# Two weighted sums behind even quads, feed-forward pieces behind odd ones, and reordered stage ends in a decoder layer

**Trace summary.** One profiled execution on the slowest core, in us unless ns is written; L12 is line 12 of the kernel. 1 busy time (PEld: TensorE's weight loads), 2 busy tenths in 40 slices (PEclk: granted clock), 3 DMA queues, 4 the chain that ended last, 5 costly groups with the idle time before them and its releaser, 6 DMA issues.

```text
span 1563.1 us, 19984 instructions
## 1 busy us (share of the span) xinstructions
PE 1425.0 (91%) x7824; PEld 724.1 (46%) x7824; DVE 1010.6 (65%) x1540; ACT 879.6 (56%) x928; POOL 639.3 (41%) x334
## 2 busy tenths in 40 slices
PE   7898998799899999989899999989899999979978
PEld 5562222477542333467552233367662233347736
DVE  2248999667457788667647778657637778756521
ACT  4448999423458777623257877732337877743210
POOL 1008889200048768310027768610007767711010
PEclk9998999899999999999999999999999999999989
DMA  5720000000300000100110000010030000000010
GB/s 163 253 92 1 1 1 1 2 0 1 123 1 1 1 1 15 43 0 1 58 66 1 1 1 14 1 42 1 8 115 1 0 1 14 1 16 0 1 57 27
DMA packets 37362, 44.10 MB, mean 28 GB/s; under 512 B 5549, under 2 KB 34561, under 8 KB 37249
## 3 DMA queue, kind: packets, MB, share of 16 engines
q1 hardware_dynamic: 37249, 42.60, 8.5%
HBM read 28.31 MB, written 14.29 MB: 27 GB/s over the span
## 4 chain that ended last, share of the span: by engine, by line
PE 72%; ACT 9%; issue 7%; DVE 6%; POOL 4%; DMA 1%; SPq 0%; ACTq 0%; POOLq 0%; DVEq 0%
PE PS L1173 13%; PE PS L1286 10%; PE PS L1187 9%; PE PS L1258 9%; PE PS L1123 7%; PE PS L1146 7%; ACT arena_t L480 4%; PE PS L1072 4%; POOL arena_t L363 3%; PE PS L1183 2%; PE PS L1110 2%; PE PS L1200 2%; PE PS L1081 2%; PE PS L1272 2%; PE PS L1100 2%
## 5 line engine op out<-in xcount | busy, mean ns | idle before, releaser
L363 POOL TENSOR_TENSOR arena_t<-arena_t 128x1024 f32<-128x1024 f32 x256 | 550.4, 2153 | 386.9 <-DVE arena_t L806 384.2
L488 ACT ACTIVATE arena_t<-arena_t 128x2048 f32<-128x2048 f32 x256 | 488.5, 1912 | 4.1 <-POOL arena_t L363 2.3
L806 DVE TENSOR_SCALAR arena_t<-PS 128x1024 f32<-128x1024 f32 x256 | 311.0, 1215 | 22.1 <-PE PS L1173 22.1
L1173 PE MATMUL PS<-kq 18*128 18x512 f32 x2048 | 293.8, 643 | 27.6 <-ACT arena_t L480 13.4
L1187 PE MATMUL PS<-arena_t,v_aug 128*32 128x512 f32 x2048 | 272.8, 606 | 2.9 <-ACT arena_t L488 2.8
L480 ACT ACTIVATE arena_t<-PS 128x512 f32<-128x512 f32 (+1 forms) x256 | 180.1, 703 | 168.2 <-PE PS L1173 168.2
L804 DVE TENSOR_SCALAR arena_t<-PS 128x512 f32<-128x512 f32 x192 | 131.3, 684 | 122.5 <-PE PS L1173 121.8
L1173 PEld LDWEIGHTS PS<-kq 18*128 18x128 f32 x2048 | 81.1, 183 | 212.1 <-ACT arena_t L480 153.3
L1286 PE MATMUL PS<-arena_m,arena_a 128*128 128x256 f32 (+1 forms) x640 | 153.0, 398 | 4.2 <-ACT arena_a L548 4.2
L1258 PE MATMUL PS<-arena_m,xT 128*128 128x308 f32 x512 | 142.2, 431 | 13.7 <-issue 7.8
L548 ACT ACTIVATE arena_a<-PS 128x512 f32<-128x512 f32 (+1 forms) x96 | 46.9, 523 | 173.0 <-PE PS L1272 171.9
(11 more groups left out here) (108 smaller groups left out, 1272.6 us busy)
## 6 DMA issues: line engine op xcount, KB each, us to landing
arena_w<-in_L_ffn_W_dram SPq DMA_DIRECT2D x8, 1024.0 KB, 8.3
m_cols_dram<-kq SPq DMA_DIRECT2D x8, 616.0 KB, 6.6
n_rows_dram<-kq SPq DMA_DIRECT2D x16, 308.0 KB
arena_m<-m_cols_dram SPq DMA_DIRECT2D x4, 1232.0 KB, 5.5
arena_m<-n_rows_dram SPq DMA_DIRECT2D x4, 1152.0 KB, 8.3
x<-in_x_dram SPq DMA_DIRECT2D x4, 1024.0 KB, 6.8
out_dram<-x SPq DMA_DIRECT2D x8, 512.0 KB, 3.1
arena_a<-in_L_xattn_Wq_dram SPq DMA_DIRECT2D x1, 1024.0 KB, 10.7
```

Of the source, the lines that this page charges most:

```text
L363: pool.tensor_tensor(zt, zt, zt, ALU.mult).then_inc(sem["z_sq_pair"], 1)
L488: act.activation(root[:, q % NBUF, :], root[:, q % NBUF, :], ACT.Sqrt, bias=-1.0).then_inc(sem["rooted"], 1)
L806: dve.tensor_scalar(root[:, q % NBUF, 2 * QW:4 * QW], PS[:, pair_bank(q):pair_bank(q) + 2, :].rearrange("p j q -> p (j q)"), 0.0, 1.0, ALU ...
L1173: mm = pe.matmul(PS[:, bank, :], kT[j * S:j * S + NF, g, kt * P:(kt + 1) * P], qT[j * S:j * S + NF, g, qh * QW:(qh + 1) * QW], start=True, ...
```

**Starting point.**

| | before |
|---|---|
| time, median of 3 runs | 1563.38 us (1560.63 to 1564.72) |
| the profiled execution: time, span | 1564.93 us, 1563.1 us |
| mean granted TensorE clock | 0.973 |
| TensorE busy | 1425.0 us (91%) |
| VectorE busy | 1010.6 us (65%) |
| ScalarE busy | 879.6 us (56%) |
| GpSimd busy | 639.3 us (41%) |
| chain that ended last | TensorE 72%, ScalarE 9%, issue 7%, VectorE 6%, GpSimd 4% |

**Reference program.**

```python
def attn(x, wq, wk, wv, wo):              # 16 heads of 16
    q, k, v = split(x @ wq.T), split(x @ wk.T), split(x @ wv.T)
    diff_sq = maximum(|q|^2 + |k|^2 - 2 q.k, 0)
    denom = maximum((1 - |q|^2) * (1 - |k|^2), 1e-6)
    distance = arccosh(maximum(1 + 2 * diff_sq / denom, 1))
    return merge(softmax(-distance) @ v) @ wo.T
def xattn(x, ctx):                        # 16 heads of 64, 77 keys
    return merge(softmax(q @ k.T / 8) @ v) @ Wo + bo
def ffn(x):                               # 8 experts, 256 -> 1024 -> 256
    e = argmax(mean(x, axis=1) @ Wr + br)
    return relu(x @ W1[e] + b1[e]) @ W2[e] + b2[e]
x = x + attn(layernorm(x)); x = x + xattn(layernorm(x), ctx); x = x + ffn(layernorm(x))
```

**Change tried.** In the quads, sums are issued in pairs behind even quads instead of one behind each, and the two feed-forward pieces of a pair of quads, like the output projections and the turns of x, move behind odd quads. At the stage ends: the front's transposes use banks 0, 1, 4 and 5; the third norm is done in two parts (6 and 2 tiles) into the area of W2; features of the next front are made between its products; products for Gm come after the batch's first instruction and partly behind the branch on the flag, whose arms are exchanged; b1 is loaded first and W1 in two parts; the last batch turns x before its last product with Nb, waits for the feed-forward activations one by one, and stores its last tile by itself.

```diff
+        x_hat3 = arena_w[:, CT * FF:CT * FF + T * C].rearrange("p (t c) -> p t c", t=T)
...
+        EARLY = T - 2
+        LN3_TILES = (slice(0, EARLY), slice(EARLY, T))
+        W1_FIRST = 2
...
-        Y_AT = (28, 32, 36, 44, 52, 56, 60)
-        O_AT = 42
-        TURN_AT = 50
+        Y_AT = (29, 33, 37, 41, 49, 57, 61)
+        O_AT = (45, 47)
+        TURN_AT = (53, 55)
+        NORM_AT = 49
...
         def hidden_slots(q):
-            return (2 * q, 2 * q + 1) if q < 4 else (q + 4, q + 5) if q < 28 and q % 2 == 0 else ()
+            return (2 * q, 2 * q + 1) if q < 4 else (q + 3, q + 4) if q < 28 and q % 2 else ()
+
+        def sums_behind(q):
+            if q >= QUADS:
+                return (q - LAG,)
+            return (q - LAG, q - LAG + 1) if q >= LAG and q % 2 == 0 else ()
...
-                sp.dma_start(W1_sb, W1[bass.ds(e, 1)].rearrange("a (c p) f -> p (a c) f", p=P)).then_inc(sem["w1_in"], 16)
-                sp.dma_start(b1_rows[:, :], b1[bass.ds(e, 1)].rearrange("a (f p) -> (a f) p", p=P)).then_inc(sem["w1_in"], 16)
+                sp.dma_start(b1_rows[:, :], b1[bass.ds(e, 1)].rearrange("a (f p) -> (a f) p", p=P)).then_inc(sem["b1_in"], 16)
+                first = W1_FIRST * P
+                sp.dma_start(W1_sb[:, :, 0:first], W1[bass.ds(e, 1), :, 0:first]
+                             .rearrange("a (c p) f -> p (a c) f", p=P)).then_inc(sem["w1_first_in"], 16)
+                sp.dma_start(W1_sb[:, :, first:FF], W1[bass.ds(e, 1), :, first:FF]
+                             .rearrange("a (c p) f -> p (a c) f", p=P)).then_inc(sem["w1_in"], 16)
...
-            store_out(B - 1)
-            sp.wait_ge(stored, 32 * B)
+            store_out(B - 1, (0, TH, T - 1, T))
+            sp.wait_ge(stored, 32 * B + 16)
...
# VectorE, stage end
+                def norm_third(i):
+                    tiles = LN3_TILES[i]
+                    norm_scale("std", 2 + i, 0, tiles.start, tiles.stop, b)
+                    for t in range(tiles.start, tiles.stop):
+                        norm_tile(xb, "xhat", 0, t, x_hat3)
+
+                def sum_third(i):
+                    tiles = LN3_TILES[i]
+                    after(dve, "xt", TH + tiles.stop // 2, b)
+                    dve.tensor_reduce(xsum[:, i, :], xT[:, :, tiles.start * P:tiles.stop * P], AX, ALU.add
+                                      ).then_inc(sem["xs"], 1)
...
-                for half in range(2):
-                    after(dve, "xt", TH + 2 * (half + 1), b)
-                    dve.tensor_reduce(xsum[:, half, :], xT[:, :, half * N // 2:(half + 1) * N // 2], AX, ALU.add
-                                      ).then_inc(sem["xs"], 1)
+                    front_features(b + 1, range(1))
+                for i in range(2):
+                    sum_third(i)
+                if b + 1 < B:
+                    front_features(b + 1, range(1, 2))
                 after(dve, "rsc", 1, b)
...
                 if b + 1 < B:
-                    front_features(b + 1)
+                    front_features(b + 1, range(2, TH))
+                    front_flag(b + 1)
                     front_gm(b + 1)
...
# TensorE, quads
+                front_gmat(b, range(2))
                 fast = load_flag(pe, b)
-                with pe.If(fast == 1):
-                    for q in range(QUADS + LAG):
-                        if q < QUADS:
-                            scores(q)
-                        if q >= LAG:
-                            weigh(q - LAG)
-                        if q < QUADS:
-                            beside(q)
-                        elif b:
-                            y_beside(b - 1, T - 1, q - QUADS)
-                with pe.Else():
+                with pe.If(fast == 0):
+                    front_gmat(b, range(2, G))
...
+                with pe.Else():
+                    front_gmat(b, range(2, G))
+                    for q in range(QUADS + LAG):
+                        if q < QUADS:
+                            scores(q)
+                        for i in sums_behind(q):
+                            weigh(i)
+                        if q < QUADS:
+                            beside(q)
+                        elif b:
+                            y_beside(b - 1, T - 1, q - QUADS)
...
# TensorE, stage end
-                x_weigh(T - 1)
-                after(pe, "pt_out", 3 * T, b)
                 if b + 1 < B:
+                    x_weigh(T - 1)
                     front_transposes(b + 1)
                     front_qk(b + 1, range(1))
-
-                for p in range(TH):
-                    transpose_x(1, p, b)
-                if b + 1 < B:
-                    front_qk(b + 1, range(1, 2))
+                    for p in range(TH):
+                        transpose_x(1, p, b)
+                    front_qk(b + 1, range(1, 3))
+                else:
+                    for p in range(TH - 1):
+                        transpose_x(1, p, b)
+                    x_weigh(T - 1)
+                    transpose_x(1, TH - 1, b)
                 after(pe, "xs", 2, b)
...
                 if b + 1 < B:
-                    front_qk(b + 1, range(2, TH))
+                    front_qk(b + 1, range(3, TH))
                     front_v(b + 1)
                     front_turns(b + 1)
-                    front_gmat(b + 1)
...
-            hidden_done(B - 1)
+            after(pe, "w2_in", PER["w2_in"], B - 1)
             for t in range(T):
                 if t >= 2:
                     after(pe, "y_res", t - 1, B - 1)
+                if t == TH:
+                    after(pe, "h_dve", FT, B - 1)
                 for part in range(4):
+                    if t == 0:
+                        after(pe, "h_act", 2 * part + 2, B - 1)
                     y_part(B - 1, t, part, y_place(t, True))
```

More of the change, by code:

```diff
@@ L158, in o_place, with tr_place, front_tr_place @@
             return PS[:, 6 if p == 2 else 7, :]
-        def tr_place(i, p):
-            return PS[:, (7, 7, 4, 5)[p] if i == 0 else p % 2, :].rearrange("p (c n) -> p c n", c=CT)
-        Y_AT = (28, 32, 36, 44, 52, 56, 60)
-        O_AT = 42
-        TURN_AT = 50
-        YQ = len(Y_AT)
-        def hidden_slots(q):
-            return (2 * q, 2 * q + 1) if q < 4 else (q + 4, q + 5) if q < 28 and q % 2 == 0 else ()
+        def tr_place(i, p, last):
+            bank = (7, 7, 4, 5)[p] if i == 0 else p if last else (0, 1, 6, 7)[p]
+            return PS[:, bank, :].rearrange("p (c n) -> p c n", c=CT)
+        def front_tr_place(p):
+            return PS[:, (0, 1, 4, 5)[p], :].rearrange("p (c n) -> p c n", c=CT)
+        EARLY = T - 2
[5 more added lines that the diff above has]
+        NORM_AT = 49
+        def hidden_slots(q):
+            return (2 * q, 2 * q + 1) if q < 4 else (q + 3, q + 4) if q < 28 and q % 2 else ()
[3 more added lines that the diff above has]
+            return (q - LAG, q - LAG + 1) if q >= LAG and q % 2 == 0 else ()
         def y_slots(q):
@@ L278, in _, with store_out @@
                 sp.wait_ge(stage_stored[st], 16 * stored_in(st, len(CHUNKS)))
-            def store_out(b):
-                for half in range(2):
[L282 to L285, removed]
+            def store_out(b, bounds):
+                for t0, t1 in zip(bounds, bounds[1:]):
+                    after(sp, "y_res", t1, b)
+                    sp.dma_start(out[b].rearrange("(t p) c -> p t c", p=P)[:, t0:t1],
+                                 X[b % 2][:, t0:t1, :]).then_inc(stored, 16)
             for b in range(B):
@@ L296, in _ @@
                 if b:
-                    store_out(b - 1)
+                    store_out(b - 1, (0, TH, T))
                     sp.wait_ge(stored, 32 * b)
@@ L365, in batch @@
                             add_b2(b - 1, (q - 8) // 2)
-                        if O_AT + 3 <= q < O_AT + 7:
-                            norm_tile(q - O_AT - 3)
+                        if NORM_AT <= q < NORM_AT + TH:
+                            norm_tile(q - NORM_AT)
                 with pool.Else():
@@ L516, in beside @@
                                 hidden_out(b - 1, s // 2, PS[:, 7, :])
-                    if q == O_AT + 2:
+                    if q == O_AT[1] + 1:
                         layer_norm_std(0, slice(0, TH), b)
-                    if TURN_AT <= q < TURN_AT + 2:
-                        xT_out(0, q - TURN_AT, b)
+                    if q in TURN_AT:
+                        xT_out(0, TURN_AT.index(q), b)
                 fast = load_flag(act, b)
@@ L556, in batch @@
                 x_exp(0)
-                layer_norm_std(1, slice(TH, T), b)
                 for t in range(1, T + 1):
-                    if t == T and b + 1 < B:
-                        front_std(b + 1)
+                    if t == 2:
+                        layer_norm_std(1, slice(TH, T), b)
+                    if t == T:
+                        if b + 1 < B:
+                            front_std(b + 1)
+                        layer_norm_std(2, LN3_TILES[0], b)
                     if t >= 3:
```

(69 more changed lines are left out.)

39 lines of the change are left out of this document (19 added, 20 removed).

**Estimate beforehand.** The prediction took ScalarE to pace batch 0's quads and TensorE to be nearly always busy in batches 1 to 3's. It summed 1563.4 + 16 - 9 - 19.5 - 4.5 = 1546.4 us, range 1536 to 1558 us.

**Effect.** New time over old: 0.9604, so faster.

The changed kernel takes 1503.49 us (median of 4 runs, 1499.89 to 1507.79) against 1564.05 us for the kernel before in the same runs: a ratio of 0.9604 with a 95% interval of 0.9551 to 0.9656. It is faster by 61 us, more than three times what was forecast.

What follows compares the result with a forecast made beforehand.

Steps and rivals of the forecast that it cites:

- the quads of batches 1 to 3: Self-attention quads after batch 0: both gaps hold 2 us of TensorE work, little idle time to remove; -3 us each, -9 us.
- Batch 0: Its quads: ScalarE paces, scores wait for their readers; +21 us, about 5 us returned by projections and turns, +16 us.
- The stage ends: Three stage ends: earlier pair 0 features remove nearly all the routing wait and low-clock loss; 6.5 us each, -19.5 us.
- The last stage end: Last batch's end: earlier, split load cuts the 6.63 us bias wait, with split norm and shorter last store; -4.5 us.

**Why the prediction was wrong.**

The forecast was 1546 us with 1536 to 1558; the kernel takes 1503.5 (ratio 0.9604 to the kernel before). The direction was right, the size was not: 17 us forecast, 61 measured. The main cause is a move in cross-attention for which the forecast had no term; made alone in the kernel before, it took off 28.5 us.

**The step that failed first: a part of the change was left out.** The sum had no term at all for cross-attention, where the trace is 28.7 us shorter. The move puts one ScalarE instruction, and one VectorE sum with it, in another place. Before, ScalarE took the root for the second half of a norm ahead of the eviction of turned probabilities. It stood there 6.87 us for statistics that VectorE made only after its next softmax step, and TensorE waited 4.53 us for the eviction and then ran its next 20 products in 7.03 us instead of 4.56, partly at 1.2 GHz. The change takes the root one tile later, and VectorE makes the sum of that tile's softmax ahead of scaling the norm. With that move undone in the changed kernel the time rose from 1503.5 to 1524.1 us; with that move alone in the kernel before it fell from 1566.3 to 1537.7 us (ratio 0.9815, 0.9784 to 0.9846). So 21 to 28 of the 61 us are this move, the largest net part.

The table load beside that root costs 1.28 us in the trace before and after alike. The Trainium skill, "ScalarE: Activation LUTs", What ACT_TABLE_LOAD costs, gives about 1.283 us for the load itself, and the trace agrees. It adds a drain of about 1.38 us to each switch of the table; here no such gap stands beside the load: after the change it runs from 663.01 to 664.29 us, behind an instruction that ends at 662.99, and the root starts at 664.30. Before, the load was not what TensorE waited for, since it ended at 664.8 us and the root started at 671.66.

**The step that was mis-sized: the quads of batches 1 to 3.** A quad is a step of self-attention with four heads, 128 keys and 512 queries. The prediction took 3 us from each batch, reasoning that TensorE was idle only 5.9 of 199 us there. They lost 10 us each (9 where only the quads' order was put back, 214.7 us against 205.7). In batch 1 that order took TensorE's idle time from 5.9 to 2.1 us, about as forecast, and its busy time from 208.8 to 203.6 us, for the same number of products. The busy part was missed by treating busy time as fixed. Two quads hold five changes between scores, sums and feed-forward products before and four after. A kernel with equally even gaps but six changes had no waits between these products, and took 1527.5 us: it was idle only 1.3 us in these quads but busy 212.8, and two quads needed 6.24 us instead of 5.91. So a change of kind costs about 0.16 us (0.33 / 2) with these shapes. The gain has two parts of like size: evener gaps, and sums issued in pairs.

The Trainium skill, "TensorEngine Tiling (Array Packing)", Key Properties, says that a switch of the tiling mode drains TensorE. The three kinds here have shapes of 18 x 128, 128 x 32 and 128 x 128, and a cost of 0.16 us without a wait agrees with that in kind; no run here parts a drain from other costs of a change.

**Batch 0: the mechanism held, its 16 us partly by luck.** It was forecast that batch 0 has nothing to fill the gap behind odd quads, that scores there wait for the square, and that this costs 21 us, of which 5 return where output projections and turns fill odd gaps. The stage takes 188.5 us against 172.5 where the old order was put back: 16 us. With the single change that batch 0 has one group of sums behind each quad again, the kernel took 1484.7 us, 18.8 less. But eight quads take 21.3 us instead of 19.6, and not the 22.2 that were forecast, since two groups of sums take 1.85 us and not 2.0 and the waits are a little shorter. Eight times 1.7 are 14 us before anything returns; slow stretches at a low clock add to that. Two errors cancelled, and in other executions the stage took more.

What the forecast did not have is the clock there. TensorE's granted clock over batch 0's quads was 0.96 with single sums, and 0.94 and 0.89 in two executions with the changed order (188.5 and 196.6 us; two more lie between). So the quads' order as a whole, +16 to +24 in batch 0 and -27 in the others, is worth little: with all of it undone the kernel took 1508.7 us, 5 more, and the intervals of the two ratios overlap. Whether the new order in all four batches gains anything is not settled by these runs; kept in batches 1 to 3 alone, it gave the fastest kernel, 1484.7 us.

**The stage ends were nearly right in size.** 6.5 us were forecast for each, from a wait of 4.12 us behind the routing and 2.7 us of low clock. Both are gone except 1.37 us, but the stage is shorter by only 5.3, 5.3 and 4.0 us (in the third, the products behind the stop that is told next took 5.23 us instead of 3.81). The program branches on a flag at a batch's start, and with its two arms exchanged TensorE stops 2.4 us there, between the products for Gm; the forecast had no term for it. With the arms in the old order the stretch from the front's first query/key products to the next scores is 43.0 us, against 45.6 after and 49.9 before, and the kernel took 1497.6 us, 6 less, with intervals that overlap. That the earlier features removed the wait behind the routing is read from the traces; no run undid that move. The last stage end was forecast at -4.5 us and gave -6.2, mostly because its wait for b1 fell from 6.63 to 3.09 us; that the rest comes from the norm in two parts was not tested.

**The account.** The two profiled executions lie 65 us apart: cross-attention -28.7, quads -17.5 (+13.4 in batch 0, -30.9 in the others), stage ends -14.6, last end -6.2, start and rest +2.0. The move of the norm's root gives most of the first by runs (20.6 where undone, 28.5 where made alone). Of the quads' 17.5 us the order gives 11 in these traces, but 5 in medians. The other 6 most likely belong to the exchanged arms: before, TensorE stopped 0.9 to 2.6 us where the arms join again, ahead of the first scores of cross-attention, and with the exchanged arms and the old order of quads the stages took 172.5 and three times 214.7 us, against 175.1, 215.9, 215.8 and 216.1 before. The higher clock behind the join is part of cross-attention's gain: in batch 0 its first scores took 6.08 us before and 4.41 after. As a whole the exchanged arms likely did not pay, since the kernel with the old arms took 6 us less.

**What to carry to other kernels.**

Read every hunk of a diff against every engine's order: the largest net part here was a move of one ScalarE instruction and one VectorE sum, in a stage that the title does not speak of. It was visible in the trace before as a long idle time of an engine in front of a tiny instruction (0.20 us of work behind 6.87 us of waiting) with another engine's products waiting behind that. Put an instruction whose input comes late behind work that is ready. TensorE's busy time is not a floor: where small products of different shapes alternate, grouping equal ones took 2.5% off it here (208.8 to 203.6 us), but a group that leaves another gap empty costs that again, and it should be used only in stages that have work for the gap.

**What the runs showed of the hardware that was not expected.**

- A change between kinds of float32 products (18 x 128, 128 x 32 and 128 x 128 weights) costs TensorE about 0.16 us without any wait in the trace: 5.91 us for two quads with four changes, 6.24 with six. Issued in pairs, groups of sums save about 0.13 us (1.99 against 1.86) and feed-forward pieces 0.20 (2.11 against 1.91).
- The granted clock over a stage of many short waits differs between executions of one order: 0.94, 0.93, 0.90 and 0.89 over batch 0's quads, 188.5 to 196.6 us, while the fuller order held 0.96. In the changed kernel's trace TensorE waited 0.86 and 1.14 us in turn ahead of every second quad's scores from 132 to 162 us; then, at 162.16 us, a pair of sums took 3.41 us instead of 1.92, and the granted clock from 162 to 166 us was 0.57 on average, close to the level of 1.2 GHz.
- TensorE stopped 2.4 to 2.5 us at the entry of the second arm of the branch in the changed kernel (2.0 to 2.7 in the others with this arrangement) and 0.4 to 3.1 us at the join behind the first arm; the first arm's entry showed no stop.
